# Macaron layer on eight cores: first-layer gathers ahead of the second-half expert weights, value weights loaded during the last slots

## What was changed

The first layer runs twelve slots half by half instead of seven, and the other 13 whole. All twelve gathers are issued ahead of any second-half weight load; before, two of these loads stood ahead of the first gather and the others between the gathers. From the thirteenth slot on a gather waits for the scatter that frees its row buffer, and the transposed rows use a ring of 13, whose last five also hold normalized rows. The value weights move to another address and are loaded in four parts during the last slots; the key and query weights are loaded in two parts each, once four row tiles of attention have landed. Attention's small buffers move into the place of two first-half weight blocks, so nine blocks instead of eleven are loaded early for the second layer, seven late, and each half has a semaphore of its own. The last input group for the scores is loaded at half its size.

```diff
-HEAD = 7
-XR, XTR = 12, 9
+HEAD = 12
+XR, XTR = 12, 13
...
+W1_EARLY = [(0, 0), (0, 1), (0, 2), (0, 3), (0, 6), (0, 7), (1, 0), (1, 1), (1, 2)]
+W1_LATE = [(h, k) for h in range(2) for k in range(KC) if (h, k) not in W1_EARLY]
...
-    wv = at("wv", 32768, [128, KC * D], BF16)
+    wv = at("wv", 180224, [128, KC * D], BF16)
...
-            t.wait_ge(s_w1, 16 * 2 * KC)
+            t.wait_ge(s_w1[p], 16 * KC)
...
-            g.wait_ge(s_idx, f + 1)
-            for s in range(5):
-                gather(s)
-                if late:
-                    load_w0(*late.pop(0))
-            done = 0
-            for s in range(NSL[f]):
-                want = 0 if f == 0 and s < HEAD else s - 1
-                for _ in range(2):
-                    if done < want:
-                        scatter(done)
-                        done += 1
-                gather(s + 5)
-                if late:
-                    load_w0(*late.pop(0))
-                scale_rows(s)
-            for s in range(done, NSL[f]):
-                scatter(s)
...
         for k in range(KC):
             load_w0(0, k)
-        load_w0(1, 0)
         g.wait_ge(s_gm, len(GROUPS))
-        load_w0(1, 1)
         clear(0)
-        slots(0, [(1, k) for k in range(2, KC)])
-        g.wait_ge(s_mm, HS[1])
...
-        load_qkv(wv, 2048, s_wv)
+        g.wait_ge(s_idx, 1)
+        for s in range(HEAD):
+            gather(0, s)
+        for k in range(KC):
+            load_w0(1, k)
+        for s in range(HEAD):
+            scale_rows(0, s)
+        lead = 2
+        for s in range(lead):
+            scatter(0, s)
+        for i in range(NSL[0] - HEAD):
+            if lead + i < HEAD + 1:
+                scatter(0, lead + i)
+            gather(0, HEAD + i)
+            if i >= 5:
+                scale_rows(0, HEAD + i - 5)
+            if i >= 6 and i % 2 == 0:
+                load_wv(i // 2 - 3)
+        for s in range(NSL[0] - 5, NSL[0]):
+            scale_rows(0, s)
+            scatter(0, s - 7)
+        for s in range(NSL[0] - 7, NSL[0]):
+            scatter(0, s)
...
         rope_table(0)
-        load_qkv(wk, 1024, s_wk)
-        load_qkv(wq, 0, s_wq)
+        g.wait_ge(s_lx[3], 16)
+        for h in range(2):
+            load_qk(wk, 1024, h, s_wk[h])
+            load_qk(wq, 0, h, s_wq[h])
...
-            p.dma_start(xtg[g % 3][:, 0:KC * 512], xt_d[g]).then_inc(s_xg[g % 3], 16)
+            p.dma_start(xtg[g % 3][:, 0:KC * m * 128], xt_d[g, :, 0:KC * m * 128]
+                        ).then_inc(s_xg[g % 3], 16)
...
-                for i in range(early):
-                    load_w1(i)
+                for h, k in W1_EARLY:
+                    load_w1(h, k)
...
-        for i in range(early, 2 * KC):
-            load_w1(i)
+        for h, k in W1_LATE:
+            load_w1(h, k)
```

More of the change, by code:

```diff
@@ L45, with turned_at, turned_user @@
 AT = [{x: i for i, x in enumerate(q)} for q in SEQ]
+TURN = [{s: AT[f][(s - 1, 0)] for s in range(1, NSL[f])} for f in range(2)]
+STAT = [{s: AT[f][(s - 4, 0)] for s in range(4, NSL[f])} for f in range(2)]
+SHIFT = [{s: AT[f][(s - 3, 0)] for s in range(3, NSL[f])} for f in range(2)]
+for _s in range(HEAD, NSL[0]):
+    TURN[0][_s] = AT[0][(_s - 1, 1)]
+    STAT[0][_s] = AT[0][(_s - 3, 0)] if _s >= HEAD + 3 else AT[0][(6 + _s - HEAD + _s - HEAD, 1)]
+    SHIFT[0][_s] = STAT[0][_s] + 1
+LATE = 5
+def turned_at(f, s):
+    return XTR - LATE + (s - HEAD) % LATE if f == 0 and s >= HEAD else s % XTR
+def turned_user(f, s):
+    if f == 0 and s >= HEAD:
+        return s - LATE if s >= HEAD + LATE else (XTR - LATE + s - HEAD if s < HEAD + LATE - 1 else None)
+    return s - XTR if s >= XTR else None
+BATCHES = [[(0, HEAD), (HEAD, NSL[0])], [(0, NSL[1])]]
+W1_EARLY = [(0, 0), (0, 1), (0, 2), (0, 3), (0, 6), (0, 7), (1, 0), (1, 1), (1, 2)]
+W1_LATE = [(h, k) for h in range(2) for k in range(KC) if (h, k) not in W1_EARLY]
 GROUPS = [(0, 4), (4, 4), (8, 4), (12, 4), (16, 2)]
@@ L182, in build_program @@
     s_w0 = ring("ld_w0_", 2)
-    s_wk, s_wq, s_wv, s_wo = sem("ld_wk"), sem("ld_wq"), sem("ld_wv"), sem("ld_wo")
+    s_wk, s_wq, s_wv, s_wo = ring("ld_wk", 2), ring("ld_wq", 2), sem("ld_wv"), sem("ld_wo")
     s_rp = ring("ld_rope", 2)
@@ L188, in build_program @@
     s_wcv = sem("st_wexp_bf")
-    s_w1 = sem("ld_w1")
+    s_w1 = ring("ld_w1_", 2)
     s_g = ring("gathered", XR)
@@ L251, in build_program, with xt_of, xn_of @@
     xTs = [at(f"xTs{i}", 180224 + i * 2048, [128, D], BF16) for i in range(XTR)]
-    xn = [at(f"xn{i}", 198656 + i * 2048, [128, D], BF16) for i in range(2)]
+    def xt_of(f, s):
+        return xTs[turned_at(f, s)]
+    def xn_of(f, s):
+        return xTs[XTR - LATE + (s + 1 - HEAD) % LATE if f == 0 and s >= HEAD else (s + 1) % XTR]
     xtg = [at(f"xtg{i}", 131072 + i * 16384, [128, KC * 512], F32) for i in range(3)]
@@ L288, in build_program @@
     pp = [at(f"pp{i}", 175424 + i * 1536, [128, 768], BF16) for i in range(2)]
[L289 to L297, removed]
+    pT = [at(f"pT{i}", o, [128, 768], BF16) for i, o in enumerate((178496, 47360))]
+    oo = at("oo", 32768, [128, D], BF16)
+    oT = at("oT", 34816, [128, D], BF16)
+    x2T = [at(f"x2T{i}", 36864 + i * 2048, [128, 512], F32) for i in range(2)]
+    msk = at("msk", 40960, [128, 3 * 384], BF16)
+    bout = at("bout", 43264, [128, D], F32)
+    x2 = [at(f"x2_{i}", 196608 + i * 4096, [128, D], F32) for i in range(2)]
+    top = [206848]
     def keep(name, n, dt, size):
@@ L413, in turn @@
                     mm = t.transpose(ptx[s % 2][:, k * 128:(k + 1) * 128],
-                                     xn[s % 2][:, k * 128:(k + 1) * 128], idb[:])
+                                     xn_of(f, s)[:, k * 128:(k + 1) * 128], idb[:])
                 mm.then_inc(s_xt, 1)
@@ L418, in slots @@
             first = [True, True]
+            turn_at = {n: s for s, n in TURN[f].items()}
             for n, (s, p) in enumerate(SEQ[f]):
-                if p == 0 and s + 1 < NSL[f]:
-                    turn(s + 1)
+                if n in turn_at:
+                    turn(turn_at[n])
                 if first[p]:
@@ L433, in slots @@
                     mm = expert_matmul(vals[s][0], p, k, big[:, (n % 4) * 512:(n % 4 + 1) * 512],
-                                       xTs[s % XTR][:, k * 128:(k + 1) * 128])
+                                       xt_of(f, s)[:, k * 128:(k + 1) * 128])
                 mm.then_inc(s_mm, 1)
@@ L462, in tensor_program @@
                               gwc[:, k * NE:(k + 1) * NE],
-                              xtg[g % 3][:, k * 512:k * 512 + m * 128],
+                              xtg[g % 3][:, k * m * 128:(k + 1) * m * 128],
                               start=k == 0, stop=k == KC - 1)
@@ L539, in dense @@
                 p0 = (a - CHUNKS[c][0]) * 128
-                t.wait_ge(s_wv, 16)
+                t.wait_ge(s_wv, 16 * 4)
                 t.wait_ge(s_tbev, TB_ORD[("ln", a)] + 1)
@@ L551, in dense @@
                 if kind == "k":
-                    t.wait_ge(s_wk, 16)
+                    t.wait_ge(s_wk[b // 4], 16)
                     wt = wk
                 else:
-                    t.wait_ge(s_wq, 16)
+                    t.wait_ge(s_wq[b // 4], 16)
                     wt = wq
@@ L737, in row_stats @@
             def row_stats(s):
-                if s >= NSL[f]:
-                    return
                 v.wait_ge(s_g[s % XR], rows_moved(f, s))
@@ L761, in slots @@
                     row_shifts(s - 1)
+            stat_at = {n: s for s, n in STAT[f].items()}
+            shift_at = {n: s for s, n in SHIFT[f].items()}
             for n, (s, p) in enumerate(SEQ[f]):
+                if n in stat_at and stat_at[n] < HEAD:
+                    row_stats(stat_at[n])
+                if n in shift_at:
+                    row_shifts(shift_at[n])
+                if n in stat_at and stat_at[n] >= HEAD:
+                    row_stats(stat_at[n])
                 if p == 0:
-                    row_stats(s + 4)
-                    row_shifts(s + 3)
                     v.wait_ge(s_t, SL[f] + s + 1)
@@ L926, in row_rstd @@
             def row_rstd(i):
-                if i < NSL[f]:
+                if lo <= i < hi:
                     rstd(smv[:, 2 * i + 1:2 * i + 2], srs[:, i:i + 1], s_st, SL[f] + i + 1, s_rs)
             def row_norm(i):
-                if i >= NSL[f]:
+                if not lo <= i < hi:
                     return
                 s.wait_ge(s_ab, SL[f] + i + 1)
-                if i >= 2:
-                    s.wait_ge(s_xt, SL[f] + i - 1)
-                s.activation(xn[i % 2][:], xs[i % XR][:], AF.Identity, bias=snb[:, i:i + 1],
+                if turned_user(f, i + 1) is not None and (f or i + 1 != HEAD):
+                    s.wait_ge(s_mm, HS[f] + AT[f][(turned_user(f, i + 1), 1)] + 1)
+                s.activation(xn_of(f, i)[:], xs[i % XR][:], AF.Identity, bias=snb[:, i:i + 1],
                              scale=srs[:, i:i + 1]).then_inc(s_xn, 1)
```

(83 more changed lines are left out.)

## The program it belongs to

```python
x = x + 0.5 * ffn(layernorm(x))      # ffn(x) = x + expert[argmax(gate @ x)] @ x, 8 experts of 1024x1024
x = x + attn(layernorm(x))           # 2 sequences of 8192, 16 heads of 64, rotary, window of 128 either side,
                                     # qkv = x @ Wqkv, out = softmax(...) v @ Wout + bout
x = x + 0.5 * ffn(layernorm(x))
```

## Baseline

| what | before |
|---|---|
| time, median of 3 runs | 972.12 us (971.93 to 977.53) |
| the profiled execution's own time | 967.85 us |
| its span on the slowest core | 966.3 us |
| PE (TensorE matmul) busy | 709.7 us, 73% |
| DVE (VectorE) busy | 527.0 us, 55% |
| ACT (ScalarE) busy | 477.0 us, 49% |
| POOL (GpSimd) busy | 324.0 us, 34% |

### Its profile

One profiled execution on the slowest core, in us unless ns is written; L12 is line 12 of the kernel. 1 busy time (PEld: TensorE's weight loads), 2 busy tenths in 40 slices (PEclk: granted clock), 3 DMA queues, 4 the chain that ended last, 5 costly groups with the idle time before them and its releaser, 6 DMA issues.

```text
span 966.3 us, 18280 instructions; the slowest of 8 cores (956.2 to 966.3 us)
## 1 busy us (share of the span) xinstructions
PE 709.7 (73%) x4968; PEld 400.8 (41%) x5048; DVE 527.0 (55%) x1377; ACT 477.0 (49%) x782; POOL 324.0 (34%) x317
## 2 busy tenths in 40 slices
PE   5830057999235787889898888889888788419996
PEld 2110023554022344455555555555566555215553
DVE  0032126777142475667667666665667544357783
ACT  0000035465053255667677756676575656126662
POOL 1043023876400343222323312222122101356874
PEclk9965568999668999999999998999999866659999
DMA  8999993653699722649677692211011493274641
GB/s 268 247 180 170 192 195 114 222 189 128 142 221 208 122 45 44 132 92 139 132 132 110 132 156 52 67 44 45 7 45 46 145 329 137 97 275 139 205 164 61
DMA packets 33677, 134.60 MB, mean 139 GB/s; under 512 B 7216, under 2 KB 8880, under 8 KB 28336
## 3 DMA queue, kind: packets, MB, share of 16 engines
q0 software_dynamic: 22784, 79.62, 41.5%
q1 hardware_dynamic: 10800, 53.82, 16.8%
HBM read 157.95 MB, written 50.33 MB: 216 GB/s over the span
## 4 chain that ended last, share of the span: by engine, by line
PE 52%; DMA 16%; DVE 13%; issue 10%; ACT 4%; POOL 2%; another core or an unknown queue 1%; DVEq 1%; SPq 0%; ACTq 0%; POOLq 0%
PE big L397 13%; PE p_d L558 11%; DMA xs<-x,idx 7%; PE p_d L543 6%; PE p_d L534 4%; DMA xtg<-xt 4%; DVE raw L859 3%; PE p_a L598 3%; DMA lx<-x 3%; PE p_t L500 2%; PE big L461 2%; DMA x<-x 2%; PE p_s L488 2%; ACT pp L972 2%; DVE p_s L809 2%
## 5 line engine op out<-in xcount | busy, mean ns | idle before, releaser
L1158 POOL TENSOR_TENSOR t<-raw,rc 128x512 bf16<-128x512 bf16 (+2 forms) x80 | 81.2, 1017 | 376.9 <-ACT raw L992 361.5
L972 ACT ACTIVATE pp<-p_s,mxn 128x384 bf16<-128x384 f32 x256 | 139.4, 584 | 92.4 <-DVE mxn L809 90.8
L397 PE MATMUL big<-w,xTs 128*128 x745 | 180.3, 393 | 3.6 <-ACT xTs L945 1.1
L809 DVE CUSTOM_DVE_ANT_0 p_s<-p_s,msk 128x384 f32<-128x384 f32 x256 | 137.5, 578 | 39.0 <-PE p_s L488 38.2
L980 ACT COPY pT<-p_t 128x768 bf16<-128x768 bf16 x128 | 102.6, 802 | 54.7 <-PE p_t L500 51.6
L397 PEld LDWEIGHTS big<-w,xTs 128*128 128x128 bf16 x768 | 75.5, 100 | 88.2 <-issue 12.8
L859 DVE TENSOR_TENSOR raw<-p_a,rsn 128x512 bf16<-128x512 f32 (+2 forms) x80 | 48.6, 608 | 81.0 <-PE p_a L569 80.4
L769 DVE SCALAR_TENSOR_TENSOR xs<-big,xs 128x512 f32<-128x512 f32 x96 | 64.8, 689 | 34.3 <-PE big L397 32.8
L920 ACT ACTIVATE lnv<-smv,epsc 128x1 f32<-128x1 f32 x48 | 14.2, 295 | 138.4 <-DVE smv L734 138.3
L413 PE MATMUL ptx<-idb,xn 128*128 128x128 bf16 x384 | 32.1, 232 | 68.2 <-ACT xn L936 68.2
L1078 POOL TENSOR_SCALAR xs<-xs,sat,sbt 128x1024 f32<-128x1024 f32 x48 | 57.4, 1196 | 54.2 <-ACT xn L936 52.3
(11 more groups left out here) (117 smaller groups left out, 1098.8 us busy)
## 6 DMA issues: line engine op xcount, KB each, us to landing
w<-wexp POOLq DMA_DIRECT2D x16, 1024.0 KB, 43.5
wexp_bf<-wexp POOLq DMA_DIRECT2D x16, 1024.0 KB, 12.2
w<-wexp_bf SPq DMA_DIRECT2D x16, 1024.0 KB, 15.4
xtg<-xt SPq DMA_DIRECT2D x5, 2048.0 KB, 18.2
lx<-x SPq DMA_DIRECT2D x18, 512.0 KB, 9.8
x<-x SPq DMA_DIRECT2D x16, 512.0 KB, 5.9
x2d<-x SPq DMA_DIRECT2D x16, 512.0 KB, 3.2
wv<-wqkv POOLq DMA_DIRECT2D x1, 2048.0 KB, 24.9
```

The source lines that it names most:

```text
L397: mm = t.matmul(dst, lhsT, w_k[p][k][:, bass.ds(v, 512)], start=k == 0, stop=k == KC - 1)
L809: v.tensor_tensor_reduce(sc, sc, edge, 1.0, -NEG, ALU.add, ALU.min, mxn[:, i:i + 1]).then_inc(s_mx, 1)
L972: s.activation(pp[j % 2][:, h * 384:(h + 1) * 384], p_s[:, h * 512: h * 512 + 384], AF.Exp, bias=mxn[:, i:i + 1], scale=-1.0).then_inc(s_e ...
L1158: g.tensor_tensor(t1[i % 3][:, 0:m * 128], raw[i % 4][:, 0:m * 128], rc[c % 2][:, f0:f0 + m * 128], ALU.mult).then_inc(s_t1, 1)
```

## A guess before measuring

Transfers were taken to bound the kernel until the first halves of the expert products are through, with TensorE full from the second halves on. Gains of 18, 26 and 4 us less 2 summed to 46, so 926 us, range 908 to 948.

## Measured

Change in run time: -2.8%.

| what | before | after |
|---|---|---|
| time, median | 974.38 us | 949.07 us |
| ratio to before | | 0.972 (0.9649 to 0.9791) |
| the profiled execution's own time | 967.85 us | 943.69 us |
| its span on the slowest core | 966.3 us (core 6) | 942.1 us (core 5) |

Both columns are of the pairs of runs made for the comparison, four of each kernel. In one of the four runs after (993.74 us) the chip was in a slower state, in which the cores of one die are granted a lower clock (0.82 of full speed instead of 0.88); the other three have a median of 946.01 us, and the ratio, like the ratios and times of the experiments, leaves such runs out. The ratio is worth 27 us (20 to 34) of 974.38.

The account below looks back on a forecast made before the run.

Parts of the forecast that it names:

- 18 us in the first layer: First layer: smaller last input group and gathers ahead of second-half loads end it near 223 instead of 247; 18 us gained.
- 26 at attention's start: Attention's start: value weights already there, key and query loads held back until four row tiles land; 26 us gained.
- 4 behind fewer early weight loads near attention's end: Before the second layer: 21.71 us go to a row tile behind eleven early weight loads; with nine, 4 us gained.
- 2 for more late ones: Second layer: seven late weight loads give back 2 us of the gain.
- 12 of 40 us of waits: Attention's start: of 40 us waiting for rows and query weights, about 12 remain; 2 us allowed for waits on halves.
- the start of the second-half loads: First layer: indices come near 78 us, twelve gathers take 21 us, then the eight second-half loads take 50 us.
- the forecast of 150: First layer: after the gathers and the eight second-half loads, the second halves start near 150 us.
- the freed row buffers: First layer: buffers freed late, together with a low clock at the start, were allowed 6 us.
- Twelve second halves: First layer: twelve second halves take 21 us, then 13 whole slots 52 us, ending near 223 us.

## Afterwards

### Why the direction held and the gain was smaller than forecast

The prediction was 926 us, 46 sooner than before, by four terms: 18 us in the first layer, 26 at attention's start, 4 behind fewer early weight loads near attention's end, less 2 for more late ones. Measured was 0.972 of the time before: a gain of 27 us, or 945 us beside the 972.12 that the prediction set out from. That lies inside the stated range of 908 to 948, near its upper end. The direction held, and the order of the two main terms. The gain was three fifths of the forecast, since all four terms came out worse: 10, 20, nothing, and less 5.9. Some luck helped it into the range: 4.3 us of the profile's gain lie inside attention, where no term had any.

**The main cause of the measured gain is that less has to land at attention's start before its first products.** Between the first row load and the first query product the median of eight cores went from 62.2 to 42.2 us. With only that part of the change undone, the stretch took 61.7 us and the kernel 0.996 of its time before: all the rest of the change, the first layer's gain less the second layer's loss, nets 0.4%. The landing times show it. Transfers issued from 236 to 300 us in the kernel before (size each, median us from issue to landing):

```profile
wv<-wqkv POOLq DMA_DIRECT2D x1, 2048.0 KB, 24.9
wk<-wqkv POOLq DMA_DIRECT2D x1, 2048.0 KB, 45.1
wq<-wqkv POOLq DMA_DIRECT2D x1, 2048.0 KB, 61.8
```

The same stretch of the changed kernel:

```profile
wk<-wqkv POOLq DMA_DIRECT2D x2, 1024.0 KB, 26.5
wq<-wqkv POOLq DMA_DIRECT2D x2, 1024.0 KB, 34.4
```

Before, the query weights were there 61.8 us after their issue, behind 4 MB of value and key weights, and TensorE stood 11.7 us for them. Now the value weights are there already, and the first query product needs only one half of each of the other two. The parts were taken apart: waiting for all of the key and query weights instead of halves brought the stretch back up to 54.2 us (12 lost) and the kernel to 959.3 us; value weights loaded behind the first layer brought it to 49.6 us (7 lost); together they make about the 20. In another run whose attention start was the changed kernel's the stretch took 45.7 us, so a difference of 3 or 4 us between two runs says nothing. The wait that holds key and query loads back until four row tiles have landed did nothing: without it the stretch took 42.4 us and the kernel had a ratio of 0.974. What counts is how much must land first; its order among rows and weights did not matter here. The Trainium skill, in DMA: Bandwidth & Descriptors, "Issuing engines are not separate DMA queues", says that transfers started by different engines end up on the same 16 transfer engines and interleave. The trace agrees: the seven row tiles of 512 KB that SyncE's queue issued while GpSimd's queue carried the key and query weights took 7.3 to 12.0 us and landed from 266.7 to 291.2 us, the weights from 271.8 to 299.4; the first row tile, ahead of the weights, took 5.2 us.

**Attention's start, 26 us forecast, 20 measured.** I expected about 12 of 40 us of waits to remain. The query wait went away whole, but the row waits did not: they were 18.86 and 9.62 us in the chain and are 9.34 and 10.26. Holding the weights back cleared the way for four tiles; the next ones came in among the key and query loads, and the second wait is of the old length.

**First layer, 18 us forecast, 10 measured, and 4.2 of that is the smaller input group.** In the five other runs of the changed kernel the first row load of attention came at 237.3 to 238.7 us instead of 240.1, so the gain is rather 10 to 13 us. The 4.2 us are from a run of the kernel before with the smaller input group alone; no run took the rest apart, and what follows is read from the traces. The step that failed first is the start of the second-half loads. I let the twelve gathers begin to land when the indices were ready, near 78 us, as if the queue were empty then. On the slowest core the gathers were issued from 73.0 us on, but the last first-half weight load landed at 87.3 us, so they stood behind what was left of three such loads. The first second-half load landed at 110.6 and the eighth at 154.2, 6.2 us each, just as reckoned from before. The gathers took about 17 us and not 21 (an estimate: from 87.3 to 110.6, less the 6.2 of one load), so the forecast of 150 became only 154. TensorE had its twelve first halves done at 131.5 us and waited 23.0 us. The Trainium skill, in DMA: Bandwidth & Descriptors, "Specifications", gives one core a limit of about 358 GB/s to and from memory. The trace comes near it: a load reads 2 MB of float32, and 2.097 MB in 6.2 us are 338 GB/s. If that limit is what binds them, another order of these loads can win some 6% at most, an estimate from these two figures; no run here shows it.

The second step is the freed row buffers. Twelve second halves were to take 21 us. On the median of eight cores 27.7 us passed between the first sum of a second half and the last of these twelve. On the four cores of one die it was 24.5 to 26.1 us, on the other die 25.8 to 30.1; that die also had the idle stretch told in the last section, whose cause is open. What all eight cores share is the thirteenth gather: it needs a row buffer that only the first scatter frees. GpSimd on the slowest core of the changed kernel, in order of time (start us, us, what; in brackets the idle time before it and what ended it):

```profile
159.36 1.07 POOL L1126 DMA_INDIRECT x<-xs,idx  x1 [31.50 <-DVE xs L808]
161.04 1.01 POOL L1126 DMA_INDIRECT x<-xs,idx  x1 [0.62 <-issue]
162.75 0.97 POOL L1126 DMA_INDIRECT x<-xs,idx  x1 [0.70 <-DVE xs L808]
165.64 1.02 POOL L1113 DMA_INDIRECT xs<-x,idx  x1 [1.92 <-DVE xs L808]
```

VectorE at the same place:

```profile
170.94 0.69 DVE L768 BATCH_NORM_STATS2 bst<-xs 128x6 f32<-128x512 f32 x1 [3.77 <-DMA xs<-x,idx]
```

GpSimd issues three scatters and then the gather, at 165.64. The bracket of that row names VectorE, but by the program the gather waits for the first scatter to land, and that landing is recorded at 164.84. On five cores the gather waited 1.5 to 1.9 us so; on the other three it followed the third scatter at once. VectorE, which takes its work in order, stands 3.77 us for its rows ahead of the sums. This wait of 1.5 to 4.6 us is there on all eight cores. At the other end seven scatters are left behind the last scaling: from the last sum to attention's first row load it was 3.8 us before and is 6.0. I allowed 6 us for all that; the late start and the slow twelve took more.

**The 21.71 us near attention's end were no gain to be had: 4 us forecast, nothing measured.** I read a row of the chain, a row tile behind eleven early weight loads, as time that fewer loads would give back. The stretch from the 113th of attention's 128 score blocks to its last sum, the median of eight cores, took 65.6 us before and 65.4 after, with nine loads. GpSimd waits there, and hardly anybody waits for GpSimd. Waits from 770 to 830 us, kernel before:

```profile
POOL x L1145 <- DMA x<-x: 46.8, 2, 39.8
...
DVE x L846 <- POOL x L1145: 4.0, 1, 4.0
```

46.8 us of waiting on GpSimd become 4.0 on the engine that uses the tile. Even these cost nothing: of the eight cores only two had such a wait on VectorE (3.3 and 4.0 us), and the stretch took 65.6 and 65.7 us there, 65.0 to 65.6 on the other six.

**The late loads cost 5.9 us, not 2.** From the first gather of the second layer to its first sum 17.6 us became 23.5, since the first gathers now share the transfers with seven weight loads where there were five. With two of the seven left out it took 17.3 us; the kernel took 0.966 of the time before, too near to the changed kernel's 0.972 for the times alone to show it.

The three stretches told above, -10.0, -20.0 and +5.9 us, leave 4.3 of the profile's 28.6 us inside attention, from the first query product to the last sum, where the change moves the addresses of small buffers and little else. This stretch took 517.0 us before and 512.7 in the profile of the changed kernel, but 515 to 519 in its five other runs; I ascribe the 4.3 us to no cause.

### What to carry to other kernels

Where a stage starts with several loads on busy transfer engines, count the bytes that must land before the first product: moving a load into the stage before, and waiting for the half that is needed, both counted here; reordering the same bytes did not. A wait in the chain is a gain only if the engine that uses the data waits too; look one step further for who waits for the waiter. And when buffers move to make room for an early load, see which loads become late by it, and what they run into.

### What the runs showed of the hardware that was not expected

In the changed kernel TensorE stood idle 2.4 to 6.7 us ahead of the thirteenth slot's transposes on the four cores of one die, and at most 0.3 us on the other four. With the holding back left out it was 4.3 to 8.1 us on the same die; with the value weights loaded late, 2.1 to 6.8 us, on the other one; in the other three runs of the changed kernel one to three cores of one die showed 4.3 us or more. These transposes wait for ScalarE's normalization of the slot, and ScalarE had stood idle before it for 3.6 to 9.2 us on those four cores of the changed kernel, 0.7 to 1.2 us on the other four. There ScalarE waits for TensorE's own count of finished products. On core 7 three steps of that count are recorded at 179.93, 180.02 and 180.11 us, though by the modelled ends of the matmuls the products were done at 171.44, 173.17 and 174.89. So by the trace's record the count came late and all at once; why, no run here shows, and the cause stays open.
